# Layer 3 of a fused four-layer kernel: rarely used experts on gathered rows, shared halves summed in PSUM

## The edit

An expert is rare if its count, as the larger of the two batches (at least 16), added to those of the rare ones before it in order of number, stays within 128. Up to eight rare experts leave the list. For each batch their tokens get 128 slots together: their numbers are made with one-hots and matmuls, their rows of `x` with all 32 gates behind them are gathered from DRAM by indirect DMA, and layer 3's conditioning product is made again for these 256 rows. Each rare expert then runs on the 256 rows, between the second pass and the third, from one of four places for weights. The sum goes to DRAM by an indirect store onto zeros, is loaded as a whole and added to `x` in the third pass. The passes for slots 2 to 5 are written out, and the loop begins at the fourth.

Besides, the two shared halves are summed in PSUM, so that one addition into `x` serves both; VectorE puts two gated additions between a product and its low part; outputs of two 128-token pieces share a PSUM bank; and the lists are made with one-column matmuls.

```diff
 @block.sync
+            sp.dma_start(XG[...rows...][:, :, 0:D], X[:]).then_inc(s_zd, 16)
+            sp.wait_ge(s_rya, 1)
+            sp.dma_start(YD[...rows...], YA3[:, 0:1, :].broadcast_to([P, NT, D])).then_inc(s_zd, 16)
...
+                if s == 2:
+                    sp.wait_ge(s_gate, 4)
+                    sp.wait_ge(s_zd, ZX3)
+                    sp.dma_start(XG[...rows...][:, :, D:XW3], G[:, :, 0:E3]).then_inc(s_zd, 16)
+            for r in range(4):
+                with sp.If(rare > r):
+                    rare_weights(r)
...
+            sp.wait_ge(s_rrows, 16 * 2 * B)
+            for c in range(NC):
+                sp.dma_start(Z[:, tiles, :], YD[...rows...][:, tiles, :]).then_inc(s_x[c], 16)
 @block.gpsimd
+            gp.wait_ge(s_tok, 4)
+            gp.wait_ge(s_zd, ZG3)
+            for b in range(B):
+                gp.indirect_dma_start(XR3[:, b, :], None, XG, IndirectOffsetOnAxis(ap=TOK[:, b:b + 1], axis=0))
+            gp.wait_ge(s_add, ONLY3 + 1)
+            for b in range(B):
+                gp.indirect_dma_start(YD, IndirectOffsetOnAxis(ap=TOK[:, b:b + 1], axis=0), YA3[:, b, :], None)
 @block.tensor
-                    for j in range(TPC):
-                        pe.wait_ge(s_yfree, TPC * UPI * i + (Y0[3] + YC + TPC * (u - 1) + j + 1))
-                        mm3(PS[:, 4 + j, 0:D], HTh[:, u % 2, 0, tok], HTl[:, u % 2, 0, tok],
-                            W2h[:, s, 0:D], W2l[:, s, 0:D], True, True).then_inc(s_y[3], 1)
+            def shared_out(c):
+                pe.wait_ge(s_hlo[3], 2 * c + 2)
+                for g in range(2):
+                    pe.wait_ge(s_yfree, Y0[3] + TPC * c + 2 * g - 2)
+                    for j in (2 * g, 2 * g + 1):
+                        for s in range(2):
+                            last = mm3(PS[:, 4 + g, (j % 2) * D:(j % 2 + 1) * D], HTh[:, s, c % 2, tok],
+                                       HTl[:, s, c % 2, tok], w2[0], w2[1], s == 0, s == 1)
+                        last.then_inc(s_y[3], 1)
+            def rare_hidden(r):
+                k = r % 2
+                pe.wait_ge(s_rwsp, r + 1)
+                if r >= 2:
+                    pe.wait_ge(s_rmid, 2 * (r - 2) + 1)
+                for g in range(2):
+                    for m in range(KD):
+                        last = mm3(PS[:, 6 + k, g * B * P:(g + 1) * B * P], wh[:, w], wl[:, w],
+                                   ZC3[0][:, m, :], ZC3[1][:, m, :], m == 0, m == KD - 1)
+                last.then_inc(s_rh, 1)
+            def rare_output(r):
+                pe.wait_ge(s_rmid, 2 * r + 2)
+                if r >= 2:
+                    pe.wait_ge(s_rya, r)
+                for b in range(B):
+                    last = mm3(PS[:, 4 + k, b * D:(b + 1) * D], RHT[k][0][:, slots], RHT[k][1][:, slots], wh, wl, True, True)
+                last.then_inc(s_ry, 1)
...
+                unit(2, 0, 0)
+                output(1, UPI - 1, 2)
+                with pe.If(rare > 0):
+                    rare_hidden(0)
+                for r in range(4):
+                    rare_expert(r)          # the next one's hidden part, then this one's output
+                with pe.If(rare > 4):
+                    for r in range(4, RARE):
+                        rare_expert(r)
+                pe.wait_ge(s_add, ONLY3 + 1)
+                for u in range(UPI - 1):
+                    unit(2, u + 1, 0)
+                    output(2, u, 0)
 @block.scalar
+            def rare_expert(r):
+                with act.If(rare > r):
+                    act.wait_ge(s_rh, r + 1)
+                    act.activation(RSI[k], PS[:, 6 + k, 0:B * P], ACT.Silu).then_inc(s_ract, 1)
+                    act.wait_ge(s_rmid, 2 * r + 1)
+                    act.activation(RHT[k][0], RMI[k], ACT.Copy).then_inc(s_ract, 1)
+                    if r + 2 < RARE:
+                        with act.If(rare > r + 2):
+                            rare_weights(r + 2)
 @block.vector
+            def unit(i, u, e):
+                mul(i, u + 1)
+                gated(i, u, e, 0)
+                low(i, u + 1)
+                gated(i, u, e, 1)
+            def rare_expert(r):
+                with dve.If(n_rare > r):
+                    dve.wait_ge(s_ract, 2 * r + 1)
+                    nc.vector.tensor_tensor(RMI[k], RSI[k], PS[:, 6 + k, B * P:2 * B * P], ALU.mult).then_inc(s_rmid, 1)
+                    if r + 2 < RARE:
+                        with dve.If(n_rare > r + 2):
+                            rare_weights(r + 2)
+                    dve.wait_ge(s_ract, 2 * r + 2)
+                    lo(RHT[k][1], RMI[k], RHT[k][0]).then_inc(s_rmid, 1)
+                    if r:
+                        rare_add(r - 1)
+                    with dve.If(n_rare < r + 2):
+                        rare_add(r)
+            many = larger count of the two batches; few = many if many <= MOST else 0; few = max(few, LEAST) where few > 0
+            link(nc.vector.tensor_tensor_scan(upto, ONE[:, 0:E3], few, 0.0, ALU.mult, ALU.add))
+            link(nc.vector.scalar_tensor_tensor(upto, upto, MOST, few, ALU.is_le, ALU.mult))
+            link(nc.vector.tensor_single_scalar(rare, upto, 0.0, ALU.is_gt))
+            link(nc.vector.scalar_tensor_tensor(often, many, 0.0, rare, ALU.is_gt, ALU.subtract))
...
-                link(nc.vector.tensor_tensor(hit, IO[0:1, 0:E3S]..., place..., ALU.is_equal))      # 1 x 1088
-                link(nc.vector.tensor_tensor(hit, hit, val..., ALU.mult))
-                link(nc.vector.tensor_reduce(wl, hit, axis=AX.X, op=ALU.add))
...
+            def merge(h):
+                dve.wait_ge(s_x[h // 2], 16 * 5)
+                link(nc.vector.tensor_tensor(X[:, tiles, :], X[:, tiles, :], Z[:, tiles, :], ALU.add))
```

More of the change, by code:

```diff
@@ new lines, in _ @@
+            for s in (4, 5):
+                e = listed(s)
+                sp.wait_ge(s_wsplit, s + W0[3])
+                sub_weights(e)
+            with sp.If(rare > 4):
+                for r in range(4, RARE):
+                    with sp.If(rare > r):
+                        rare_weights(r)
+            sp.wait_ge(s_rrows, 16 * 2 * B)
+            for c in range(NC):
+                tiles = slice(c * TPC, (c + 1) * TPC)
+                sp.dma_start(Z[:, tiles, :], YD[0:B * SEQ].rearrange("(t p) d -> p t d", p=P)[:, tiles, :]
+                             ).then_inc(s_x[c], 16)
@@ L886, in ffn3 @@
-                hidden(0, 0, True)
-                logits(3)
[L888 to L897, removed]
@@ new lines, in counts, with lists @@
+                def counts():
+                    pe.wait_ge(s_oh, 4)
+                    nc.tensor.matmul(PS[:, 6, 0:B * E3], ONE[:], SC[:, 6, 0:B * E3],
+                                     start=True, stop=True).then_inc(s_rank, 1)
+                def lists():
+                    pe.wait_ge(s_oh, 5)
+                    for k in range(3):
+                        last = nc.tensor.matmul(PS[0:1, 6, 128 + 40 * k:168 + 40 * k], COL3[:, k:k + 1], ident[:, 0:40],
+                                                start=True, stop=True)
+                    last.then_inc(s_rank, 1)
@@ new lines, in rare_ranks, with rare_table @@
+                def rare_ranks():
+                    pe.wait_ge(s_oh, 6)
+                    nc.tensor.matmul(PS[:, 7, 0:NT], TM[:, 0, :], SM[:, 5, :], start=True, stop=True)
+                    nc.tensor.matmul(PS[:, 7, NT:2 * NT], ONE[:], SM[:, 5, :], start=True, stop=True).then_inc(s_rank, 1)
+                def rare_table():
+                    for b in range(B):
+                        pe.wait_ge(s_inv, 15 + (1 + NC) * 2 + b + 1)
+                        for n in range(TPB):
+                            last = nc.tensor.matmul(PS[:, 6, 2 * b:2 * b + 2], SOH[b][:, n, :], IDR[:, b * TPB + n, :],
+                                                    start=n == 0, stop=n == TPB - 1)
+                    last.then_inc(s_invp, 1)
@@ new lines, in rare_x, with rare_z @@
+                def rare_x():
+                    pe.wait_ge(s_rrows, 16 * B)
+                    for k in range(KD):
+                        for b in range(B):
+                            last = nc.tensor.transpose(PS[:, 7, (k * B + b) * P:(k * B + b + 1) * P],
+                                                       XR3[:, b, k * P:(k + 1) * P], ident[:])
+                    last.then_inc(s_tps, 1)
+                def rare_z():
+                    pe.wait_ge(s_tlo, TR0["rare"] + 1)
+                    for b in range(B):
+                        for m in range(KD):
+                            for k in range(KD):
+                                w = slice(k * D + m * P, k * D + (m + 1) * P)
+                                last = mm3(PS[:, 6 + b, m * B * P:(m + 1) * B * P], W3h[:, b, w], W3l[:, b, w],
+                                           XC3[0][:, k, :], XC3[1][:, k, :], k == 0, k == KD - 1)
+                    last.then_inc(s_ch, 1)
@@ new lines, in rare_output @@
+                def rare_output(r):
```

(237 more changed lines are left out.)

368 lines of the change are left out of this document (239 added, 129 removed).

## The computation

```python
z = einsum('bsi,bij->bsj', x, weight[ids]) + bias[ids][:, None, :]     # one 256x256 matrix per batch
shared_out = silu(z @ shared_gate_w.T) * (z @ shared_up_w.T) @ shared_down_w.T     # 256 hidden
routing_weights = softmax(z @ router_weight.T)                         # 32 experts
corrected = routing_weights + e_score_bias
_, top_idx = top_k(corrected, 6)
top_w = take_along_axis(routing_weights, top_idx, -1); top_w = top_w / clip(top_w.sum(-1), 1e-12)
combine = zeros((T, 32)).at[arange(T)[:, None], top_idx].add(top_w)
gate, up = split(einsum('th,eih->tei', z, gate_up_proj), 2)            # 128 hidden per expert
y = einsum('tei,ehi->teh', silu(gate) * up, down_proj)
x = x + einsum('teh,te->th', y, combine) + shared_out
```

## Baseline

| | us |
|---|---|
| median of 3 runs (range) | 1324.09 (1321.57 to 1325.58) |
| profiled execution, its own time | 1322.34 |
| its span in the profile | 1320.7 |
| TensorE matmul busy | 1139.0 (86%) |
| TensorE weight loads busy | 1058.1 (80%) |
| VectorE busy | 979.4 (74%) |
| ScalarE busy | 653.6 (49%) |
| GpSimd busy | 503.3 (38%) |
| mean granted TensorE clock | 0.916 of full |

### One profiled run, no edit

The page is one execution under the profiler, slowest core; times in us unless marked ns, Lnnn a source line. Parts: engine busy times, 40 slices in busy tenths (PEclk is TensorE's granted clock), DMA queues, the critical chain, the costliest instruction groups (busy, mean ns, idle before and its releaser), DMA issues.

```text
span 1320.7 us, 26954 instructions
## 1 busy us (share of the span) xinstructions
PE 1139.0 (86%) x8142; PEld 1058.1 (80%) x8142; DVE 979.4 (74%) x1695; ACT 653.6 (49%) x1365; POOL 503.3 (38%) x341
## 2 busy tenths in 40 slices
PE   5788969999999999999687399978389686899997
PEld 3577859999999999999655399976389665788886
DVE  6766886888888888888376578845478648777775
ACT  3434327677667766677155277722266352222222
POOL 5000025888878888887300334420167300000000
PEclk8889979999999999999878599988599887999999
DMA  7200327777777777777401456531268500000001
GB/s 185 80 17 5 128 74 262 218 230 238 240 239 218 229 243 241 235 219 196 77 24 65 187 211 228 185 113 65 100 197 245 171 12 1 25 24 24 24 24 64
DMA packets 72468, 183.56 MB, mean 139 GB/s; under 512 B 14051, under 2 KB 47587, under 8 KB 60131
## 3 DMA queue, kind: packets, MB, share of 16 engines
q1 hardware_dynamic: 50690, 143.34, 31.7%
q0 software_dynamic: 21728, 39.65, 12.2%
HBM read 155.09 MB, written 27.87 MB: 139 GB/s over the span
## 4 chain that ended last, share of the span: by engine, by line
PE 67%; DVE 13%; issue 9%; DMA 5%; ACT 2%; POOL 1%; POOLq 1%; SPq 1%; DVEq 0%; another core or an unknown queue 0%; ACTq 0%
PE ps L682 21%; PE ps L683 21%; PE ps L684 21%; PE ps L806 2%; DVE hidden_lo L1428 1%; DMA y_rows<-w_raw,slot_rows 1%; PE ps L694 1%; DMA w_raw<-z_rows,slot_rows 1%; DVE x_tok L1807 1%; DVE featA_lo L1428 1%; DMA z_tok<-in_L_w 1%; DVE x_tok L1761 1%; DVE featB_lo L1428 1%; DVE w_lo L1428 1%; POOL w_raw L584 1%
## 5 line engine op out<-in xcount | busy, mean ns | idle before, releaser
L1225 ACT ACTIVATE hidden_f<-ps,b_block 128x256 f32<-128x256 f32 x432 | 221.1, 512 | 173.9 <-PE ps L684 160.6
L584 POOL DMA_INDIRECT x_tok<-z_gate_rows,slot_rows x76 | 206.7, 2720 | 231.0 <-DVE slot_rows L1595 159.5
L1428 DVE TENSOR_TENSOR hidden_lo<-hidden_f,hidden_hi 128x512 fp32r<-128x512 f32 x300 | 195.3, 692 | 67.3 <-ACT hidden_hi L1264 36.6
L1226 ACT ACTIVATE hidden_hi<-ps,b_block 128x256 fp32r<-128x256 f32 x432 | 223.0, 516 | 0.0
L682 PE MATMUL ps<-w_hi,featA_hi 128*128 128x256 f32 (+1 forms) x624 | 179.1, 287 | 8.7 <-DVE featA_lo L1428 4.3
L683 PE MATMUL ps<-w_lo,featA_hi 128*128 128x256 f32 (+1 forms) x624 | 178.1, 285 | 0.0
L684 PE MATMUL ps<-w_hi,featA_lo 128*128 128x256 f32 (+1 forms) x624 | 177.8, 285 | 0.0
L682 PE MATMUL ps<-featB_hi,hidden_hi 128*128 128x256 f32 x608 | 173.3, 285 | 0.0
L683 PE MATMUL ps<-featB_lo,hidden_hi 128*128 128x256 f32 x608 | 171.4, 282 | 0.0
L684 PE MATMUL ps<-featB_hi,hidden_lo 128*128 128x256 f32 x608 | 170.3, 280 | 0.0
L612 POOL DMA_INDIRECT x_rows<-w_raw,slot_rows x76 | 129.0, 1698 | 36.4 <-issue 21.9
(11 more groups left out here) (388 smaller groups left out, 3124.9 us busy)
## 6 DMA issues: line engine op xcount, KB each, us to landing
scratch<-in_L_w SPq DMA_DIRECT2D x48, 1024.0 KB
z_tok<-in_L_w SPq DMA_DIRECT2D x29, 1024.0 KB, 6.0
x_tok<-in_L_w SPq DMA_DIRECT2D x19, 1024.0 KB
b_block<-in_L_ffn_b POOLq DMA_DIRECT2D x60, 128.0 KB, 3.7
z_tok<-in_L_w SPq DMA_DIRECT2D x12, 512.0 KB
scratch<-in_L_w SPq DMA_DIRECT2D x12, 512.0 KB
z_rows<-z_tok SPq DMA_DIRECT2D x8, 512.0 KB, 2.9
z_tok<-y_rows SPq DMA_DIRECT2D x8, 512.0 KB, 5.4
```

The costliest lines, as they stand in the source:

```text
L584: gp.indirect_dma_start(XBL[L][:, k, tt, :], None, ZD if L else ZD0, bass.IndirectOffsetOnAxis(ap=TOK[:, q * BTT + tt:q * BTT + tt + 1], a ...
L1225: act.activation(HF[:, f // 2, part], ps, func, bias=b1)
L1226: act.activation(HTh[:, k, f // 2, part], ps, func, bias=b1).then_inc(s_hhi[L], 1)
L1428: return nc.vector.tensor_tensor(out, full, hi.bitcast(F32), ALU.subtract)
```

## Measured

The edit saved 3.8% of the run time.

The kernel takes 1274.23 us (median of 4 runs, 1269.35 to 1275.89) against 1323.66 us (4 runs) before. The ratio is 0.9621, 95% interval 0.9589 to 0.9653: 49.4 us or 3.8% faster. The profiled execution has a span of 1273.9 us.

What follows compares the result with a forecast made beforehand. TensorE was taken to set the pace where the change acts; -33.4 (a pair) - 14 (first pair) + 14 (rare section) + 2 (VectorE) = -31.4, from 1324.1 to about 1292 us, range 1256 to 1308.

Steps and rivals of the forecast that it cites:

- pairs of full slots go: In layer 3's loop, two or three rare experts cut full pairs from six to five: minus 33.4 us.
- how many experts are rare: Nine or ten routed experts in use in layer 3, two to four of them rare; two or three gives 1292 us.
- the other case: With four rare experts another pair may go for some 5 us more of chain, ending at 1264 us.
- the second pair: Ranks, one-hots and merges put some 12 us on VectorE; slack of 7.3 us in each of two pairs leaves about 2.
- the first pair: Shared experts' pair loses about 14 us: 16 of 32 additions into x, list operations, eight waits for ScalarE's copy.
- the section for rare experts: Each rare expert goes alone through an engine chain, 4 to 5 us each; 14 us with start and last addition.
- no gain per full slot: VectorE's new order gains nothing per routed slot, as TensorE is busy for all 33.44 us of a pair.
- The trip of the rows through DRAM: Strongest way to slower: no expert rare enough, six pairs stay, the trip stalls both sides, near 1332 us; slower 0.07.

## Review

### Why the prediction was right in direction and range, and where it missed

The forecast was 1292 us with a range of 1256 to 1308; the kernel takes 1274.23 us, against 1323.66 before. 1292 us was the sum for two or three rare experts; that 1274 lies in the range rests on its lower end, which allowed for four.

**The main cause, forecast rightly in kind: pairs of full slots go.** TensorE runs a pair of expert slots on all 2048 tokens in 33.44 us, and it is busy for all of it, so a pair less is 33.4 us less. The list of full experts lost two pairs, 66.9 us. With no expert allowed to be rare, and everything else of the change in place, the kernel took 1327.2 us, 0.3% more than before: without the lost pairs there is no gain at all. With three rare experts it took 1303.4 us and with two 1298.5 us, in both cases with five pairs; with four it has four pairs and takes 1274.2 us. A rare expert pays by the pair that it frees.

**Missed: how many experts are rare.** The forecast took two or three as the likeliest, one pair less, and named four as the other case, at 1264 us. The trace of the kernel after shows the product of a rare expert four times, and eight full slots, two of them the shared halves. The trace before told that nine or ten experts were in use, and could not tell how the tokens were spread over them. For two rare experts the forecast of 1292 us compares with 1298.5 us measured, for three with 1303.4, for four 1264 with 1274.2: each time 6 to 11 us too low.

**Missed: the second pair.** The extra work there was booked on VectorE, whose slack would take all but 2 us. It took 9.1 us (32.27 to 41.37), since the preparation of the rare rows is also TensorE's work: 48 matmuls and transposes in the trace, about 5.6 us, on the engine that is busy without a gap. With the whole rare path removed the second pair took 34.88 us, and with the path in place but no expert rare 41.07. The other 2.6 us (34.88 against 32.27) came without the rare path; 1.4 of them are matmuls of the shared halves that moved here from the first pair. The second pair is the mis-sized term, and most of the 6 to 11 us. Its 2 us did not follow from its own figures either: two slacks of 7.3 us hold more than the 12 us booked on VectorE.

**Nearly right: the first pair.** It was to lose 14 us by fewer additions, shorter lists and no waits for ScalarE's copy, and lost 12.1 (68.86 to 56.75). With the whole rare path removed it took 57.15 us, so the loss is from the rework; no run tells the three items apart. By their own prices they come to more than 14: 7.7 us for 16 additions, 3.8 for three list operations and 5.6 for eight waits of 0.70 us in the trace before. Part of the loss only moved: 12 of TensorE's matmuls and four of the 16 additions now fall in the second pair. At its end VectorE works through routing and the product ahead of it in program order before it splits the third slot's weights, and TensorE waits 3.81 us for that split; then it runs its next 12 matmuls at half the clock. TensorE's timeline of the kernel after:

```profile
1127.25 0.39 PE L789 MATMUL ps<-featA_hi,w_lo 128*128 128x512 f32 x1
...
1131.45 0.79 PE L787 MATMUL ps<-featA_hi,w_hi 128*128 128x512 f32 x1 [3.81 <-DVE w_lo L1717]
1132.04 0.63 PE L788 MATMUL ps<-featA_lo,w_hi 128*128 128x512 f32 x1
```

**Right in sum, by luck: the section for rare experts.** The forecast was 14 us for two or three and 19 for four; measured beside the unit that lies in it (4.21 us), 13.1 for two, 14.9 for three, 18.2 for four. But one more rare expert costs about 2.5 us ((18.2 - 13.1) / 2) and not 4 to 5, as one expert's matmuls run while the other's chain goes on (TensorE makes the second one's hidden part from 1183.94 to 1186.14, and VectorE multiplies the first one's at 1184.60), and some 8 us are fixed: with none at all the section still cost 7.5 us. The two errors cancelled.

**Right: no gain per full slot.** VectorE's new order removes its waits for ScalarE before the low part, 36.6 us in the 48 units before and 1.0 us in those of the kernel with no rare expert (the last figures of each line):

```profile
L1428 DVE TENSOR_TENSOR hidden_lo<-hidden_f,hidden_hi 128x512 fp32r<-128x512 f32 x48 | 33.2, 692 | 36.6 <-ACT hidden_hi L1264 36.6
...
L1717 DVE TENSOR_TENSOR hidden_lo<-hidden_f,hidden_hi 128x512 fp32r<-128x512 f32 x48 | 32.9, 684 | 1.1 <-ACT hidden_hi L1502 1.0
```

Yet products stay 4.18 us apart, and from the second product of the third pair to the end the kernel with no rare expert takes 138.50 us (1188.90 to 1327.4) against 138.38 before. The trip of the rows through DRAM, feared as the way to slower, did not show: in the third pair, where the rows are merged, TensorE is busy 33.47 of 33.47 us.

**Where it went, in sum.** 66.9 us for two pairs, 12.1 in the first pair, against 18.2 for the section and 9.1 in the second pair: 51.7 us, and the medians differ by 49.4. The rework aside from rare experts is worth 7.6 us by itself (1314.1 against 1321.7 us with the whole rare path removed); with the path in place but no expert rare, the path's own cost of 13.1 us takes it back.

### What to carry to other kernels

Where work comes in pairs (or blocks) of fixed size, count the pairs before you price the items: moving one item out is worth a whole pair or nothing, and here three moved out were no better than two. When a side path feeds the busiest engine, price its small preparing matmuls on that engine, not only the vector work. And a section written out for more cases than occur can cost time when it is skipped, 7.5 us here where none occurred; look for the branches in the busiest engine's own queue.

### What the runs showed of the hardware

**A skipped branch cost up to 2.2 us, and not the same each time.** With no rare expert TensorE ran no matmul for 5.38 us at the section. From 1180.24 to 1183.65 us its queue passed five branches over code for eight experts that is not run: four of 0.21 to 0.34 us and one, over the last four experts, of 2.20 us. VectorE stood for 2.68 us, 2.09 of them behind its own branch over the last four. The last four are skipped with two, three and four rare experts as well. There TensorE's branch over them took 1.48, 0.44 and 0.45 us, and VectorE was past its own in 0.51 to 0.52 us each time. So the skip has no one price. Of DMA transfers of the kind "instruction" the trace of the kernel with no rare expert has these from 1180.50 to 1182.60 us (queue, kind, packets, MB, busy share of 16 engines):

```profile
q8 instruction: 1, 0.02, 2.9%
q14 instruction: 1, 0.01, 1.6%
```

The 16 KB packet lasts from 1181.30 to 1182.27 us, and TensorE's branch ends 1.4 us after it; with two rare experts such a packet ends at 1182.98 and the branch at 1184.38, again 1.4 us later. The 8 KB packet ends at 1181.24, and VectorE goes on 1.35 us after it. In the kernels with three and four, where TensorE's branch took 0.44 and 0.45 us, the last such packet had ended 2.1 and 1.5 us before the branch began. The Trainium skill, "Runtime: NRT & Kernel Launch", section "Instruction fetch mechanics", says that a taken branch to a place outside the fetched pages must wait for them to be loaded. The times agree with that; the profile does not name the engine that a packet is for, so that the branches waited for these packets is inferred and not shown.

**Half clock after a stop.** Busy time by stretch of the kernel after, a wait of TensorE and what follows, twice (granted clock is the third figure from the end):

```profile
1178.50:1181.50 3.00, 0.87 (x8) 0.67 (x6) 3.00 (x7) 0.63 (x1) 0.00 (x0) 1.00 0.00 0
1181.50:1185.20 3.70, 3.69 (x18) 3.69 (x19) 2.09 (x5) 0.53 (x2) 0.00 (x0) 0.55 0.00 0
1127.40:1131.45 4.05, 0.24 (x3) 0.00 (x1) 3.51 (x8) 0.63 (x1) 0.00 (x0) 0.91 0.00 0
1131.45:1137.20 5.75, 5.75 (x15) 4.58 (x16) 1.10 (x4) 0.60 (x1) 0.00 (x0) 0.50 0.56 125
```

After a stop of 3.81 us TensorE ran at a granted clock of 0.50, the 1.2 GHz level, with matmuls of 512 columns 0.43 us apart instead of 0.23: 12 of them cost about 2.4 us. After a stop of 2.13 us it fell to 0.55 on the mean of the next 3.7 us. So a stop there cost more than its own length. The Trainium skill, "TensorE: Matmul & The Clock Gate", section "Wait — 56ns, not 53.3ns?", puts such matmuls 426.7 ns apart at 1.2 GHz, with which the trace agrees at 0.43 us, and 215.7 ns at 2.4 GHz, where the trace has 0.23 us.
